# Attention with routed experts on one Trainium2 core: the copy of the product with V moves from VectorE to ScalarE

## The chip, the cores and the metric

One Trainium2 chip, one of its cores. The metric is the device time of one execution in microseconds; the profile comes from one execution recorded on the chip. Names of the engines in the rows: PE is TensorE (PEld its weight loads), DVE is VectorE, ACT is ScalarE, POOL is GpSimd, SP is SyncE, which issues most transfers.

## What is computed

A block of a transformer over four sequences of 1024 tokens of width 256, in float32. The attention has 16 heads of 16 columns each; the softmax runs over all keys, and the causal mask is laid over it afterwards. The second half routes each token to two of eight experts.

```python
x = content                                     # (4, 1024, 256)
n = layernorm(x)
Q, K, V = n @ Wq, n @ Wk, n @ Wv                # 16 heads of 16
alpha = softmax(Q K^T / 4)                      # over all 1024 keys
alpha = where(causal, alpha, 0)
x = x + layernorm(alpha @ V)
n = layernorm(x)
w, idx = top_k(softmax(n @ router), 2); w /= sum(w)
x = x + layernorm(sum over the experts e of w_e * (gelu(n @ w_fc[e]) @ w_proj[e]))
```

## The kernel before, in words

The work falls into a first stage (norm and projections, to about 170 us), the attention (to about 840 us), a tail in which the router's work and the last of the attention are interleaved (to about 900 us), and the experts, which are TensorE's matmuls nearly throughout.

The attention takes the 64 pairs of sequence and head in 16 groups of four (`NGR`, `GH`). Each group has 32 **units** (`U`), and each engine walks through the same sequence of units (`body(p, u, units)`, called by `groups` for p = 2 to 17; the first units run interleaved with the projections). At unit k of pass p an engine does what is due there for group p and what is due for one of the two groups before it; the lists `at_chunk`, `at_piece`, `at_poc`, `at_turn`, `at_norm` and so on, written out by hand with fixed lags, give the unit of each step, and `due` and `live` pick the steps. All engines work in order. The steps are:

- **Pair** (L1224, TensorE): the scores of 128 queries with all 1024 keys into two banks of PSUM. **Reduction** (L1867, VectorE): their negated maximum for each query, over both banks.
- **Corner** (L1041, ScalarE): for half of the pairs the exponentials of the masked part, whose sum belongs in the denominator.
- **Maxima** (GpSimd L803 to L809, TensorE L1418, ScalarE L1030, GpSimd L816): after the eight pairs of a head, GpSimd splits the maxima into three bfloat16 parts, TensorE transposes them, and they become extra rows of Q.
- **Chunk** (L1206, TensorE): the transposed scores less the maxima, 128 keys by up to 512 queries, into one bank. ScalarE takes the exponential (L1023) into SBUF; there are 48 in a group.
- **Burst** or piece (L1252, TensorE): the product of one block of keys with V for the four heads, accumulated in bank 7. The first eight bursts of a group make the half with queries 512 to 1023, the last four the half with queries 0 to 511. The first burst of each half overwrites bank 7 and therefore waits (L1243) until the half before has been copied out (`s_poc`).
- **Copy** (L1840, VectorE; in the diff): the finished half, 128x512 float32, from bank 7 to `po_sb` in SBUF. It is due at unit 2 for the first half and at unit 12 for the second, both two passes after the group's own.
- **Turn** (L1403, TensorE): four 128x128 transposes of that half, two units later. **Normalization** (L1850, L1853, L1858, VectorE): division by the denominator into `yx`, at the same unit, ahead of the unit's reduction.

The banks 0 to 6 are given out in turn to pairs, chunks, maxima and turns by a list computed ahead (`ring_banks`), in the order of the units; before it writes a bank TensorE waits for the last reader of its former content (`ring_free`), which is a reduction, a corner, an exponential, a cast or a normalization.

From pass 6 on, and so for the copies of groups 4 to 13, the norm after the attention is worked on in the same units: statistics on VectorE (`bn_y` at units 7 and 8, `var_y` at 9, `bn_x` at 18 and 19), `root_y` on GpSimd at unit 10 (L782), a scaling by ScalarE (`scale_y`, L1000) at units 12 and 13 and another (`scale_x`, L992) at 26 and 28, and additions on GpSimd (L850). In ScalarE's body `scale_x` and `scale_y` stand first. From pass 16 on the router's work is due in the same manner: ScalarE copies the transposed tokens and the router's result out of their banks (`copy_x2`, L979; `copy_l`, L985), and VectorE chooses and places the experts. Behind its last unit ScalarE loads the table for Gelu (L1088) and begins with the experts (L1094).

Of the kernel before, what the change touches and what calls it, by code (L numbers as in the profile page):

```python
# [5 lines left out]
def sandwich(nc, x_d, wq_d, wk_d, wv_d, router_d, wfc_d, wproj_d, out_d):  # L6
# [41 lines left out]
    with ctx:  # L48
# [371 lines left out]
        def due(at, k):  # L420

            return [(n, x // U) for n, x in enumerate(at) if x % U == k]

        def live(p, back):

            return not isinstance(p, int) or 0 <= p - back < NGR
# [35 lines left out]
        def tail(at, p, k):  # L462

            if not isinstance(p, int) or p < NGR:
                return []
            return [n for n, x in enumerate(at) if x == U * (p - NGR) + k]
# [466 lines left out]
        def _(act):  # L933
# [61 lines left out]
            def scale_y(p, j):  # L995
                m = p - FIRST_LN
                t = 2 * m + j
                if j == 0:
                    act.wait_ge(s_rsy, m + 1)
                nc.scalar.mul(yx[:, t, :], yx[:, t, :], rstd[:, 0, j:j + 1]).then_inc(s_ysc, 1)  # L1000

            def body(p, u, units=range(U)):
                for k in units:
                    if ln_live(p) and k in SCALE_X:
                        scale_x(p, SCALE_X.index(k))
                    if ln_live(p) and k in SCALE_Y:
                        scale_y(p, SCALE_Y.index(k))
                    for i in tail(at_copy_l, p, k):
                        copy_l(i)
                    for n in tail(at_copy_x, p, k):  # L1010
                        copy_x2(*divmod(n, KC))
                    for i in tail(at_gate, p, k):
                        exp_gate(i)
                    for c, back in due(at_chunk, k):
                        if not live(p, back):
                            continue
                        g = p - back
                        bank = bk(ring_bank("chunk", g, c))
                        act.wait_ge(s_ST, NCH * g + c + 1)
                        b, hl = divmod(c, GH)  # L1020
                        q0 = first_query(b)
                        wait_pos(act, s_pv, NBU * g + b - NET + 1)
                        nc.scalar.activation(et_sb[b % NET][:, hl, q0:512], bank[:, q0:512], ACT.Exp).then_inc(s_expB, 1)  # L1023
                    for hl, back in due(at_m, k):
                        if not live(p, back):
                            continue
                        h = GH * (p - back) + hl
                        act.wait_ge(s_mtp, h + 1)
                        wait_pos(act, s_ex, h)
                        nc.scalar.copy(mT[MROW:MROW + MR, :],  # L1030
                                       bk(turn_bank(hl, p - back))[MROW:MROW + MR, 0:P]).then_inc(s_mtc, 1)
                    for x, back in due(at_corner, k):
                        if not live(p, back) or not is_corner(x):
                            continue
                        g, (hl, j) = p - back, divmod(x, QT)
                        i, b = ROWS[j], pair_bank(g, x)
                        if corners(x) == 0:
                            wait_pos(act, s_dt, g - 2)
                        act.wait_ge(s_max, U * g + x + 1)
                        part = ps[:, b:b + 2, :].rearrange("p b n -> p (b n)")[:, (i + 1) * P:N]  # L1040
                        nc.scalar.activation(part, part, ACT.Exp, bias=negmax[:, hl % 2, i:i + 1],  # L1041
                                             accum_out=den_u[:, (u - back) % NSL, hl, i:i + 1]).then_inc(s_crn, 1)
# [475 lines left out]
        def _(dve):  # L1518
# [281 lines left out]
            def body(p, u, units=range(U)):  # L1800
                for k in units:
                    if isinstance(p, int) and p == NGR and k == 0:
                        dve.wait_ge(s_max, QT * NH)
                        dve.wait_ge(s_crn, NCO * NGR)
                        wait_pos(dve, s_expB, LOW_CHUNK)
                        wait_pos(dve, s_mtc, LOW_MAXIMA)
                        wait_pos(dve, s_norm, LOW_TURN)
                        nc.vector.memset(bk(3), 0.0).then_inc(s_bz, 1)
                    for n in tail(at_bn_y, p, k):
                        four_bn_y(n)  # L1810
                    for n in tail(at_var_y, p, k):
                        var_y(four_c0(n), TPC)
                    for n in tail(at_add, p, k):
                        four_add(n)
                    for n in tail(at_bn_x, p, k):
                        four_bn_x(n)
                    for n in tail(at_var_x, p, k):
                        var_x(four_c0(n), TPC)
                    for n in tail(at_scale, p, k):
                        four_scale(n)  # L1820
                    for i in tail(at_choose, p, k):
                        choose(i)
                    for i in tail(at_place, p, k):
                        place(i)
                    if at_tail(AT_TOTALS, p, k):
                        totals_early()
                    if at_tail(AT_TAKE, p, k):
                        take_early()
                    if at_tail(AT_INDEX, p, k):
                        indices_early()  # L1830
                    if at_tail(AT_COPY0, p, k):
                        copy_x(0, 0)
                    for j, back in due(at_poc, k):
                        if not live(p, back):
                            continue

                        g, hf = p - back, HALVES[j]
                        dve.wait_ge(s_pv, NBU * g + (ends[j] + 1))
                        wait_pos(dve, s_T4, 2 * (g - 1) + (j + 1))
                        nc.vector.tensor_copy(po_sb[:, hf * 512:(hf + 1) * 512], bk(7)).then_inc(s_poc, 1)  # L1840
                    for j, back in due(at_norm, k):
                        if not live(p, back):
                            continue
                        g, v, hf = p - back, (u - back) % NSL, HALVES[j]
                        o4 = bk(ring_bank("turn", g, j)).rearrange("p (i h r) -> p i h r", i=HQ, h=GH)
                        sl = slice(HQ * hf, HQ * hf + HQ)
                        dve.wait_ge(s_T4, 2 * g + (j + 1))
                        if hf == 0:
                            dve.wait_ge(s_crn, NCO * (g + 1))
                            nc.vector.tensor_tensor(den_t[:, :, :], o4[:, :, :, DH],  # L1850
                                                    den_u[:, v].rearrange("p h i -> p i h"), ALU.add).then_inc(s_dt, 1)
                            dve.wait_ge(s_dt, g + 1)
                        nc.vector.reciprocal(rden[:, sl, :], den_t[:, :, :] if hf == 0 else o4[:, :, :, DH])\  # L1853
                          .then_inc(s_rc, 1)
                        dve.wait_ge(s_rc, 2 * g + (j + 1))
                        hh, bb = (GH * g) % H, (GH * g) // H
                        dst = yx[:, ds(bb * QT + HQ * hf, HQ), ds(hh * DH, GH * DH)]
                        nc.vector.tensor_tensor(dst.rearrange("p i (h d) -> p i h d", h=GH), o4[:, :, :, 0:DH],  # L1858
                                                rden[:, sl, :].unsqueeze(3).to_broadcast([P, HQ, GH, DH]),
                                                ALU.mult).then_inc(s_norm, 1)  # L1860
                    if live(p, 0):
                        hl, i, b = k // QT, ROWS[k % QT], pair_bank(p, k)
                        dve.wait_ge(s_S, U * p + k + 1)
                        if k % QT == 0:
                            wait_pos(dve, s_sp, 4 * (GH * p + hl - 1))
                            wait_pos(dve, s_crn, HQ * (GH * p + hl - 1))
                        nc.vector.tensor_reduce(negmax[:, hl % 2, i:i + 1], ps[:, b:b + 2, :],  # L1867
                                                AX.XY, ALU.max, negate=True).then_inc(s_max, 1)
                    if ln_live(p) and k in STEADY:
                        steady(p, k)  # L1870
# [182 lines left out]
```

## Time and profile before

| | |
|---|---|
| three runs | 1465.29, 1460.56, 1463.38 us; median 1463.38 |
| the profiled execution | 1459.96 us, of which the profile's span is 1458.2 |
| TensorE busy | 1291.6 us, 89% of the span |
| VectorE busy | 891.1 us, 61% |
| ScalarE busy | 830.6 us, 57% |
| GpSimd busy | 639.6 us, 44% |
| the copies L1840 | 32, together 21.9 us of VectorE |

The shares are over the whole span. The attention and the experts have different limits, so the stretch of the attention, where the 32 copies lie (the first starts at 189.3 us, the last at 896.6), has to be read by itself.

### The profile page before, as it was taken

How to read it: one execution, taken by the hardware profiler on the slowest of the kernel's cores; microseconds unless marked ns; L12 is line 12 of the kernel's file. 1: busy time of each engine (PE TensorE's matmuls, PEld its weight loads, DVE VectorE, ACT ScalarE, POOL GpSimd, SP SyncE). 2: the span in 40 equal slices, each digit the busy share in tenths (PEclk: the TensorE clock that was granted, in tenths of full speed). 3: DMA queues.
4: the chain of work that ended last, by engine and by line, in shares of the span. 5: the costliest groups of instructions: out<-in, count | busy, mean ns of one | idle time of the engine just before them, and what ended most of it. 6: DMA issues, size and time to landing. Idle time of an engine off the chain costs nothing.

```text
span 1458.2 us, 28211 instructions
## 1 busy us (share of the span) xinstructions
PE 1291.6 (89%) x9518; PEld 803.3 (55%) x9519; DVE 891.1 (61%) x1661; ACT 830.6 (57%) x1754; POOL 639.6 (44%) x810
## 2 busy tenths in 40 slices
PE   6788888999889998989888777999999999999990
PEld 3444233333333333333333336999999999999980
DVE  4577899888999999999999878721111111111115
ACT  4666888888888998889988753211111111111114
POOL 3244444544556555565555513333333333333335
PEclk9999999999999999999999999999999999999995
DMA  3765832113331123311351414666666666666647
GB/s 122 170 159 131 269 46 45 22 24 44 45 44 24 23 44 45 44 29 16 44 102 59 145 59 133 180 177 180 181 180 181 181 181 181 181 180 181 181 109 234
DMA packets 100403, 166.81 MB, mean 114 GB/s; under 512 B 12400, under 2 KB 67568, under 8 KB 100304
## 3 DMA queue, kind: packets, MB, share of 16 engines
q1 hardware_dynamic: 86672, 146.87, 37.7%
q0 software_dynamic: 13632, 18.69, 8.1%
q8 instruction: 54, 0.88, 0.3%
q14 instruction: 45, 0.37, 0.1%
HBM read 130.76 MB, written 34.77 MB: 114 GB/s over the span
## 4 chain that ended last, share of the span: by engine, by line
PE 61%; DVE 15%; issue 12%; POOL 5%; ACT 4%; DMA 2%; SPq 0%; POOLq 0%; ACTq 0%; DVEq 0%
PE ps L1356 17%; PE ps L1372 16%; PE ps L1252 10%; DVE negmax L1867 8%; PE ps L1224 7%; PE ps L1206 6%; PE ps L1161 2%; ACT wfc L1023 2%; POOL wfc L929 1%; ACT ps L1041 1%; PE ps L1345 1%; PE ps L1418 1%; POOL mres L805 1%; POOL mparts L809 1%; POOL mparts L803 1%
## 5 line engine op out<-in xcount | busy, mean ns | idle before, releaser
L1867 DVE TENSOR_REDUCE negmax<-ps 128x1 f32<-128x1024 f32 x512 | 603.8, 1216 | 80.8 <-PE ps L1224 78.8
L1023 ACT ACTIVATE wfc<-ps 128x512 f32<-128x512 f32 (+3 forms) x768 | 385.6, 541 | 63.9 <-PE ps L1206 55.9
L1094 ACT ACTIVATE wfc<-ps 128x512 f32<-128x512 f32 x142 | 84.8, 597 | 422.8 <-PE ps L1356 422.8
L1356 PEld LDWEIGHTS ps<-yx,wfc 128*128 128x128 f32 x2272 | 265.3, 192 | 4.1 <-issue 0.8
L1356 PE MATMUL ps<-yx,wfc 128*128 128x128 f32 x2272 | 266.8, 276 | 0.0
L1372 PE MATMUL ps<-arena,wfc 128*128 x1136 | 257.3, 380 | 0.8 <-issue 0.6
L917 POOL DMA_INDIRECT expert_out<-wfc,rt x71 | 112.5, 1584 | 300.9 <-DVE wfc L1798 289.5
L1224 PE MATMUL ps<-arena 96*128 96x512 bf16 x704 | 217.6, 385 | 20.5 <-ACT wfc L1023 8.1
L1041 ACT ACTIVATE ps<-ps,negmax 128x512 f32<-128x512 f32 (+3 forms) x256 | 210.8, 823 | 32.0 <-DVE negmax L1867 30.2
L1372 PEld LDWEIGHTS ps<-arena,wfc 128*128 128x128 f32 x1136 | 210.3, 190 | 27.1 <-issue 1.5
L837 POOL TENSOR_TENSOR wfc<-wfc,causal 128x512 f32<-128x512 f32 x128 | 163.2, 1275 | 139.4 <-ACT wfc L1023 62.7
L1206 PE MATMUL ps<-arena 120*128 120x512 bf16 (+3 forms) x528 | 162.5, 363 | 32.2 <-ACT ps L1041 25.7
L1252 PE MATMUL ps<-wfc 128*16 128x128 f32 (+4 forms) x2304 | 164.8, 386 | 0.9 <-issue 0.9
L1798 DVE TENSOR_SCALAR wfc<-ps,rt 128x256 f32<-128x256 f32 x71 | 34.3, 483 | 203.4 <-PE ps L1372 203.4
L1786 DVE SCALAR_TENSOR_TENSOR rt<-yx,rt 128x1 f32 (+1 forms) x71 | 15.5, 218 | 200.0 <-PE ps L1345 200.0
L1206 PEld LDWEIGHTS ps<-arena 120*128 120x128 bf16 x528 | 45.9, 98 | 147.1 <-ACT ps L1041 52.8
L1224 PEld LDWEIGHTS ps<-arena 96*128 96x128 bf16 x704 | 65.7, 98 | 105.6 <-ACT wfc L1023 28.7
L1224 PE MATMUL ps<-wfc 96*128 96x512 bf16 x320 | 98.2, 380 | 2.3 <-DVE negmax L1867 0.6
L1252 PEld LDWEIGHTS ps<-wfc 128*17 128x17 f32 (+1 forms) x2304 | 63.8, 98 | 60.5 <-issue 49.9
L1206 PE MATMUL ps<-wfc 120*128 120x512 bf16 (+3 forms) x240 | 72.7, 357 | 20.8 <-ACT ps L1041 13.3
L816 POOL TENSOR_TENSOR arena<-mT,dmask 24x1024 bf16<-24x1024 bf16 x44 | 83.3, 1894 | 13.4 <-ACT mT L1030 11.1
L803 POOL TENSOR_TENSOR mparts<-negmax,zero 128x8 bf16<-128x8 f32 x64 | 12.8, 200 | 170.0 <-issue 120.0
(213 smaller groups left out, 1208.4 us busy)
## 6 DMA issues: line engine op xcount, KB each, us to landing
wfc<-in_L_ffn_w_fc SPq DMA_DIRECT2D x71, 1024.0 KB, 5.3
arena<-qk_parts SPq DMA_DIRECT2D x132, 128.0 KB, 5.5
qk_parts<-x SPq DMA_DIRECT2D x32, 384.0 KB, 2.8
arena<-in_L_ffn_w_proj SPq DMA_DIRECT2D x8, 1024.0 KB, 8.2
wfc<-qk_parts SPq DMA_DIRECT2D x60, 128.0 KB, 5.7
expert_out<-rt SPq DMA_DIRECT2D x3, 1408.0 KB, 11.3
yx<-in_L_attn_content SPq DMA_DIRECT2D x8, 512.0 KB, 4.4
x<-in_L_attn_content SPq DMA_DIRECT2D x1, 4096.0 KB, 15.6
```

The lines of the kernel that those rows point to most:

```text
L816: pool.tensor_tensor(qs[(u - back) % NSL][MROW:MROW + MR, hl, :] .rearrange("p (i q) -> p i q", i=QT), mT[MROW:MROW + MR, :].unsqueeze(1). ...
L837: pool.tensor_tensor(md_sb[b % NET], et_sb[b % NET][:, :, q:q + P], causal[:, :].unsqueeze(1).to_broadcast([P, GH, P]), ALU.mult).then_inc ...
L917: pool.indirect_dma_start(out=ys_d, in_=yslot[t % 2], in_offset=None, out_offset=bass.IndirectOffsetOnAxis(ap=tok[:, t:t + 1], axis=0), co ...
L1023: nc.scalar.activation(et_sb[b % NET][:, hl, q0:512], bank[:, q0:512], ACT.Exp).then_inc(s_expB, 1)
L1041: nc.scalar.activation(part, part, ACT.Exp, bias=negmax[:, hl % 2, i:i + 1], accum_out=den_u[:, (u - back) % NSL, hl, i:i + 1]).then_inc(s ...
L1094: nc.scalar.activation(hidT[s][:, 4 * hf:4 * hf + 4, :], bk(1 + hf).rearrange("p (c t) -> p c t", c=4), ACT.Gelu).then_inc(s_ge, 1)
L1206: nc.tensor.matmul(bk(ring_bank("chunk", g, c))[:, q0:512], ks[v][0:MROW + MR, hl, i * P:(i + 1) * P], qs[v][0:MROW + MR, hl, hf * 512 + q ...
L1224: ins = nc.tensor.matmul(bk(pair_bank(p, k) + hf), qs[u][0:SROWS, hl, i * P:(i + 1) * P], ks[u][0:SROWS, hl, hf * 512:(hf + 1) * 512], sta ...
L1252: ins = nc.tensor.matmul(out[32 * hl:32 * hl + rows, q0:q1], lhs, rhs, start=(i == 0 and piece == 0 and n == 0), stop=False, skip_group_ch ...
L1356: ins = nc.tensor.matmul(bk(1 + hf)[:, c * P:(c + 1) * P], w1[s][:, kc * FF + (4 * hf + c) * P:kc * FF + (4 * hf + c + 1) * P], xsT[:, kc, :],
L1372: ins = nc.tensor.matmul(bk(5 + s)[:, 0:D], hidT[s][:, c, :], arena[:, ds(off + c * D, D)], start=(c == 0), stop=(c == FC - 1))
L1867: nc.vector.tensor_reduce(negmax[:, hl % 2, i:i + 1], ps[:, b:b + 2, :], AX.XY, ALU.max, negate=True).then_inc(s_max, 1)
```

## The change

ScalarE copies each finished half instead of VectorE. The step stands at the same units as before, with the same two waits (for the product of that half, `s_pv`, and for the transposes of the half of the same kind in the group before, which read `po_sb`, `s_T4`) and raises the same semaphore. In VectorE's body it stood ahead of the normalization and the unit's reduction. In ScalarE's body it stands behind `scale_x` and `scale_y` and ahead of the router's copies, the unit's exponentials, the cast of the maxima and the corner.

```diff
@@ ScalarE's body @@
                     if ln_live(p) and k in SCALE_X:
                         scale_x(p, SCALE_X.index(k))
                     if ln_live(p) and k in SCALE_Y:
                         scale_y(p, SCALE_Y.index(k))
+                    for j, back in due(at_poc, k):
+                        if not live(p, back):
+                            continue
+
+                        g, hf = p - back, HALVES[j]
+                        act.wait_ge(s_pv, NBU * g + (ends[j] + 1))
+                        wait_pos(act, s_T4, 2 * (g - 1) + (j + 1))
+                        nc.scalar.copy(po_sb[:, hf * 512:(hf + 1) * 512], bk(7)).then_inc(s_poc, 1)
                     for i in tail(at_copy_l, p, k):
                         copy_l(i)
@@ VectorE's body @@
-                    for j, back in due(at_poc, k):
-                        if not live(p, back):
-                            continue
-
-                        g, hf = p - back, HALVES[j]
-                        dve.wait_ge(s_pv, NBU * g + (ends[j] + 1))
-                        wait_pos(dve, s_T4, 2 * (g - 1) + (j + 1))
-                        nc.vector.tensor_copy(po_sb[:, hf * 512:(hf + 1) * 512], bk(7)).then_inc(s_poc, 1)
                     for j, back in due(at_norm, k):
```

## Rows read from the trace of the kernel before

**Rows 1.** The page's chain that ended last, shares by engine.
```profile
PE 61%; DVE 15%; issue 12%; POOL 5%; ACT 4%; DMA 2%; SPq 0%; POOLq 0%; ACTq 0%; DVEq 0%
```

**Rows 2.** Table by stretch: PE, PEld, DVE, ACT, POOL busy (instructions), clock, DMA share, GB/s.
```profile
384.00:800.00 416.00, 372.32 (x3031) 137.00 (x3030) 381.30 (x470) 371.44 (x812) 231.22 (x351) 1.00 0.26 43
...
840.00:880.00 40.00, 31.55 (x331) 14.98 (x331) 30.25 (x196) 24.04 (x52) 8.72 (x8) 0.91 0.17 58
```

**Rows 3.** Groups of instructions: count, busy us, mean ns, idle before, its releaser.
```profile
L1840 DVE COPY wfc<-ps 128x512 f32<-128x512 f32 x32 | 21.9, 686 | 6.2 <-PE ps L1252 6.2
```

**Rows 4.** Timeline at the copy of unit 2: start, us, operation, count, [idle before <-releaser].
```profile
460.49 0.69 DVE L1840 COPY wfc<-ps 128x512 f32<-128x512 f32 x1 [0.30 <-PE ps L1252]
460.55 0.60 PE L1224 MATMUL ps<-wfc 96*128 96x512 bf16 x2
460.75 1.36 ACT L1023 ACTIVATE wfc<-ps 128x384 f32<-128x384 f32 x3 [0.19 <-PE ps L1206]
...
461.19 2.35 DVE L1867 TENSOR_REDUCE negmax<-ps 128x1 f32<-128x1024 f32 x2
...
462.44 0.77 ACT L1041 ACTIVATE ps<-ps,negmax 128x640 f32<-128x640 f32 x1 [0.33 <-DVE negmax L1867]
```

**Rows 5.** One line's instructions, ns least/median/most, first and last start.
```profile
L979 ACT COPY x2T<-ps x16: 579/592/592, 821.6 to 916.6; 128x512 f32<-128x512 f32 x16
```

**Rows 6.** Timeline at the copy of unit 12, in a group with the norm.
```profile
472.37 0.60 PE L1224 MATMUL ps<-wfc 96*128 96x512 bf16 x2
472.89 0.41 PE L1252 MATMUL ps<-wfc,vone 128*17 128x128 f32 x8
...
474.36 0.68 DVE L1840 COPY wfc<-ps 128x512 f32<-128x512 f32 x1
474.57 0.51 ACT L1000 ACTIVATE yx<-yx,rstd 128x256 f32<-128x256 f32 x1 [0.34 <-POOL rstd L782]
474.73 0.60 PE L1224 MATMUL ps<-wfc 96*128 96x512 bf16 x2
...
474.99 0.58 ACT L1023 ACTIVATE wfc<-ps 128x512 f32<-128x512 f32 x1
475.26 1.05 PE L1252 MATMUL ps<-wfc 128*17 128x512 f32 x8
475.47 0.50 ACT L1000 ACTIVATE yx<-yx,rstd 128x256 f32<-128x256 f32 x1
...
476.60 0.63 PE L1403 MATMUL ps<-ident,wfc 128*128 128x128 f32 x4
477.26 0.18 DVE L1850 TENSOR_TENSOR den_t<-ps,den_u 128x16 f32<-128x16 f32 x1
```

**Rows 7.** Timeline behind it; and L1000's idle time before it (us, times).
```profile
480.52 0.20 POOL L803 TENSOR_TENSOR mparts<-negmax,zero 128x8 bf16<-128x8 f32 x1 [3.76 <-DVE negmax L1867]
...
481.62 0.23 PE L1418 MATMUL ps<-identb,mparts 128*24 128x128 bf16 x1
...
  POOL rstd L782: 3.0, 9
```

**Rows 8.** Timeline at the copy of unit 12, in a group before the norm.
```profile
248.36 1.69 ACT L1023 ACTIVATE wfc<-ps 128x512 f32<-128x512 f32 x3
250.38 0.88 ACT L1041 ACTIVATE ps<-ps,negmax 128x768 f32<-128x768 f32 x1 [0.34 <-DVE negmax L1867]
...
251.40 0.17 DVE L1850 TENSOR_TENSOR den_t<-ps,den_u 128x16 f32<-128x16 f32 x1
```

**Rows 9.** Timeline of the tail, group 14, copy of unit 12.
```profile
841.33 0.69 DVE L1840 COPY wfc<-ps 128x512 f32<-128x512 f32 x1
...
842.12 1.05 PE L1252 MATMUL ps<-wfc 128*17 128x512 f32 x8 [0.91 <-issue]
```

**Rows 10.** Timeline of the tail's end: Gelu's table load, the last turn.
```profile
888.33 1.28 ACT L1088 ACT_TABLE_LOAD   x1
...
897.37 0.66 PE L1403 MATMUL ps<-ident,wfc 128*128 128x128 f32 x4 [0.27 <-DVE wfc L1840]
```

## The prediction

> **What bounds the kernel now.** I read the chain of waits first [rows 1]: TensorE's own work is 61% of it, VectorE's 15%, ScalarE's 4%, so a move between the two latter matters only where one of them holds TensorE. The table by stretch [rows 2] then says how near they are: from 384 to 800 us VectorE is busy 381.30 of 416 us, TensorE 372.32, ScalarE 371.44, and the shares decide nothing. The copies' own group [rows 3] gives 0.69 us for one and 6.2 us of VectorE's idle time ahead of all 32, put down to the product that they copy. The code puts two into every group of heads, one at unit 2 (queries 512 to 1023, below "copy 0") and one at unit 12 ("copy 1"). So I read the timeline around one of each, then a group before the layer norm's work begins, then the tail. Where I say how many read alike, I compared all 16.
>
> **Copy 0, all groups [rows 4].** VectorE has been idle for 0.30 us when the product ends, copies from 460.49 to 461.18, and starts its next reduction at 461.19. That reduction wants both matmuls of the pair that TensorE starts at 460.55, and these end at 460.55 + 0.60 = 461.15. So the copy lies wholly in the wait for the pair, and VectorE gains 0.04 us at most without it. ScalarE is free at about 460.5 and would next start an exponential at 460.75, when its chunk arrives. With the copy in front, which holds its queue for 0.48 us (below), that one starts at 460.98, 0.23 us late; it and the two behind it then run into the 0.33 us that ScalarE waits for VectorE at 462.44. The copy ends at 461.09, before TensorE's next burst wants bank 7 (461.79 in the timeline). The 14 steady groups agree to 0.02 us. Sum: 0. Without that cover it is 0.23 a group.
>
> **What one copy costs ScalarE.** Its own 512-column copy out of a bank, L979, takes 0.59 us from start to end [rows 5]. The queue is held for less, since the next operation starts before that end: between two starts around a 512-column exponential lie 0.48 us (474.99 and 475.47, [rows 6]), and three in a row take 1.69 [rows 8], which makes (1.69 - 0.59) / 2 = 0.55. I take 0.48, the case with nothing to wait for, and 0.59 for the result.
>
> **Copy 1 in the groups with the norm's work [rows 6].** Here VectorE is behind: its copy follows two reductions without a gap, at 474.36, and ends at 475.04. The next two reductions could each start 0.60 us earlier. But the normalization after them, at 477.26, waits for the four transposes that TensorE starts at 476.60 and ends at 477.22, and TensorE comes to these in program order, behind the first burst of the next group at 475.26; that burst overwrites bank 7 and so waits for this very copy. What counts is when the copy ends. On ScalarE it stands behind the scaling L1000, which starts at 474.57 after 0.34 us of waiting for GpSimd. What followed L1000 started at 474.99; the copy takes that place and ends at 474.99 + 0.59 = 475.58, 0.54 later than today. Today's margin: the burst at 475.26 starts 0.53 after its pair (474.73), that at 472.89, which waits for no copy, 0.52 after its pair (472.37), so today's wait costs nothing; and in the tail, where a burst does wait, it starts 0.10 after the copy's end (842.02 to 842.12, [rows 9]), so that 475.26 - 0.10 - 475.04 = 0.12 us are spare. TensorE slips by 0.54 - 0.12 = 0.42, ScalarE's queue by 0.48, and the normalization, though VectorE is free, by TensorE's 0.42. Is it given back? Behind the normalization VectorE runs four reductions without a gap; the second ends a head, GpSimd's split of the maxima has waited 3.76 us for it at 480.52, and TensorE's transposition of the maxima at 481.62 waits for GpSimd [rows 7]. All four engines hang on that chain, so none stands still where the slip could vanish: it stays. Nine groups have the wait before L1000 (3.0 us, 9 times, [rows 7]); at 0.42 to 0.48 each they give 3.8 to 4.3, and I take 4.0. In the tenth, GpSimd is early and ScalarE would end the copy 0.08 us later than VectorE does, within the 0.12 spare: 0.1 at most.
>
> **Copy 1 in the four groups before [rows 8].** Without L1000 ScalarE would copy from 248.36 to 248.95, before VectorE's end at 249.22, but TensorE's burst isn't held by it. The 0.48 us of queue go into the wait of 0.34 us at 250.38 and another of 0.32 behind it. The normalization at 251.40 is held by a reduction, and the transposes would allow 251.35: -0.05 each, -0.2 together.
>
> **The tail.** In the last group but one [rows 9] VectorE is in the router's work and copies from 841.33 to 842.02, 1.9 us after the product's end; TensorE has idled 0.91 us when its burst starts at 842.12. ScalarE would be free at 839.63 and done at 840.22, and the burst could follow its chunks at about 841.15: -0.97. The small copy for the router behind it is late by 0.48, just when TensorE wants it. In the last group copy 0 delays one operation of VectorE from 877.99 to 878.13: -0.14. At the very last copy TensorE waits 0.27 us for VectorE [rows 10], and on ScalarE that copy could run from 895.16, the product's end, to 895.75: -0.27. ScalarE is in order there too: its table load for Gelu, 1.28 us at 888.33 with a 0.20 us activation behind it, is queued behind the copy, so Gelu starts at 897.2 instead of 894.6. The product that needs it starts at 898.87 (898.6 with the gain) and covers this by 0.8 us; without the cover it would cost up to 2.6. Sum: -0.97 - 0.14 - 0.27 = -1.4. The experts' stage behind it is TensorE's own work and passes this on.
>
> **The sum.** +4.0 + 0.1 - 0.2 - 1.4 = +2.5 us. The profiled execution took 1459.96 us (span 1458.2), 3.4 less than the median of the three runs. I put the difference on the median: 1463.38 + 2.5 = 1465.9.
>
> **Rivals.**
> (1) ScalarE's time is on the path in every group. For it: ScalarE is busy 371 of 416 us [rows 2] and hands TensorE its banks back. Against: it still waits 0.33 us behind copy 0 and 0.34 behind copy 1 of the early groups. In full it is 28 copies x 0.48 = 13.4, less 1.4 in the tail: +12.0, 1475.4. In part, copy 0's 0.23 in 14 groups on top of my sum, it is +5.7, 1469.1. It turns on whether a bank that ScalarE gives back 0.23 us later is the one that TensorE wants next.
> (2) VectorE's relief reaches the path: 14 copies 1 x 0.60 = 8.4 and the tail's 1.4, -9.8, 1453.6. For it: behind copy 1 VectorE runs without a gap for some 9 us in 10 of the 14 groups. Against: the normalization can't start before the transposes. It decides only if ScalarE's copy ends by 475.16, so that nothing else slips, and the transposes aren't what the normalization waits for.
> The Trainium skill ("Perfetto Trace Analysis", Optimizing Scalar/DVE Operations) says that if VectorE is saturated, offloading some work to ScalarE may make sense. VectorE is 92% busy here, and this rule gives rival 2.
> (3) TensorE's granted clock is 0.91 in 840 to 880 us [rows 2], against 1.00 before; a tail shifted by a few us may meet the slow part otherwise, some 2 us either way.
> (4) Each change between exponential and copy loads a table: 32 x 1.28 = 41 us at least. L979 stands between exponentials in the tail with no load beside it, so this is nearly excluded.
>
> **How the numbers follow.** My forecast, with its own range of 1462 to 1469.5, has 0.55; rival 1 in full or part 0.27; rival 2 in full or part 0.13; rival 3 is inside the ranges; rival 4 0.01; 0.04 are left for what I don't see. 0.3% of the time, about what a measurement of this kernel can tell from no change, is 4.4 us. The forecast lies inside that except for its upper edge; rival 1 lies outside but for its mildest forms. So slower 0.34, within 0.54, faster 0.12. The range goes from 1458.5 (the tail's gain without the slip, with 2 us of clock and 1.5 of scatter) to 1474 (most of rival 1).
>
> **What the profile after will show.** If right: the first burst behind copy 1 starts 0.95 us after its pair instead of 0.53 in nine groups, and 0.53 to 0.55 in the other five; ScalarE's wait of 0.33 us at copy 0 shrinks to 0.1 and the reduction at unit 2 starts as late after its pair as now; a group with the norm's work takes 0.4 us longer; TensorE's 0.91 us in the tail are gone. Wrong would be: groups longer by 0.9 us or more (rival 1), shorter groups (rival 2), table loads among the exponentials (rival 4), or Gelu holding back the first expert.

## The result and the profile after

The changed kernel takes 1466.99 us (median of 20 runs, 1462.72 to 1470.42) against 1461.96 us before (median of 20, 1456.5 to 1465.29): ratio 1.0035, interval 1.0025 to 1.0044. It is 5 us slower, a little more than the 4.4 that I called telling from no change; I had forecast +2.5. The profiled execution took 1466.62 us (span 1464.8), 6.7 more than the profiled execution of the kernel before, so the single pair of traces shows somewhat more than the medians do.

The page of the changed kernel, part 1 (busy us, share, instructions):

```profile
PE 1294.8 (88%) x9518; PEld 804.2 (55%) x9519; DVE 872.7 (60%) x1629; ACT 842.6 (58%) x1786; POOL 640.7 (44%) x810
```

VectorE gave away 18.4 us of busy time in 32 instructions, ScalarE took 12.0 in 32 (1754 before). So there isn't one table load more. The Trainium skill ("ScalarE: Activation LUTs", Table sets: the hidden batching unit) says that copy belongs to every set, and the trace agrees. The copies' own line in the changed kernel, and what waited behind them:

```profile
L1015 ACT COPY wfc<-ps x32: 565/586/597, 189.6 to 902.7; 128x512 f32<-128x512 f32 x32
  PE ps L1260: 7.9, 4
```

A copy takes 0.59 us, as L979 had promised [rows 5]; its own wait for the product is 7.9 us in four cases together, all of them in the tail.

**Copy 0**, timeline of the changed kernel, to be laid beside [rows 4]:

```profile
462.72 0.59 ACT L1015 COPY wfc<-ps 128x512 f32<-128x512 f32 x1
462.79 0.60 PE L1232 MATMUL ps<-wfc 96*128 96x512 bf16 x2
463.20 1.16 ACT L1031 ACTIVATE wfc<-ps 128x384 f32<-128x384 f32 x3
...
463.42 2.36 DVE L1867 TENSOR_REDUCE negmax<-ps 128x1 f32<-128x1024 f32 x2 [1.01 <-PE ps L1232]
...
464.68 0.77 ACT L1049 ACTIVATE ps<-ps,negmax 128x640 f32<-128x640 f32 x1 [0.32 <-DVE negmax L1867]
```

The reduction starts 0.63 us after its pair; before it was 0.64. VectorE now idles 1.01 us there where it idled 0.30 and copied. ScalarE's first exponential comes 0.22 late (0.41 after the pair, not 0.20), but the three take 1.16 and not 1.36, since the later two had been waiting for their chunks. Its wait in front of the corner is the same to 0.01 (0.32, before 0.33). In the steady groups copy 0 costs and gives nothing. In the tail, where the router's copies stand behind it, it is otherwise (below).

**Copy 1, group 6**, timeline of the changed kernel beside [rows 6]:

```profile
476.82 0.51 ACT L1000 ACTIVATE yx<-yx,rstd 128x256 f32<-128x256 f32 x1 [0.35 <-POOL rstd L782]
476.97 0.60 PE L1232 MATMUL ps<-wfc 96*128 96x512 bf16 x2
477.24 0.57 ACT L1015 COPY wfc<-ps 128x512 f32<-128x512 f32 x1
...
477.90 1.05 PE L1260 MATMUL ps<-wfc 128*17 128x512 f32 x8 [0.34 <-issue]
478.19 0.51 ACT L1000 ACTIVATE yx<-yx,rstd 128x256 f32<-128x256 f32 x1
...
479.33 0.63 PE L1411 MATMUL ps<-ident,wfc 128*128 128x128 f32 x4
...
480.00 0.18 DVE L1850 TENSOR_TENSOR den_t<-ps,den_u 128x16 f32<-128x16 f32 x1 [1.05 <-PE ps L1411]
```

The burst starts 0.93 us after its pair (before 0.53), the forecast 0.95. VectorE waits 1.05 us for the transposes: what the move saved it is waiting time. And one number that I hadn't foreseen: the transposes start 1.43 after the burst, before 1.34, in a group without L1000 (copy at 248.6) 1.21. Something other than the burst holds them, by 0.1 more than before.

**A group's length** I read from the first transposes of group 9 to those of group 10, a stretch at full clock in every kernel shown. Before (first two rows) and changed:

```profile
599.31 0.60 PE L1403 MATMUL ps<-ident,wfc 128*128 128x128 f32 x4
643.86 0.60 PE L1403 MATMUL ps<-ident,wfc 128*128 128x128 f32 x4
```

```profile
603.02 0.60 PE L1411 MATMUL ps<-ident,wfc 128*128 128x128 f32 x4
648.08 0.60 PE L1411 MATMUL ps<-ident,wfc 128*128 128x128 f32 x4
```

44.55 and 45.06: 0.51 us longer. The pattern of banks repeats every three groups, and compared group by group at equal clock (groups 4, 6, 9, 10, 11, 12, and 13 by its eighth bursts, since the transposes of group 14 already belong to the tail) it is 0.51 or 0.52 each time; groups 0, 1 and 3 are 0.01 to 0.03 shorter. Ten groups make +5.1 to +5.2 us in the steady part, where I had +3.9.

**The clock.** The table by stretch shows TensorE's granted clock at half, its lower level of 1.2 GHz, in a few short stretches. Those of the changed kernel from group 0 to the experts, but for the one at 300 us that both have:

```profile
436.60:440.00 3.40, 3.40 (x15) 0.69 (x12) 2.87 (x3) 2.10 (x6) 1.45 (x5) 0.51 0.00 0
518.50:521.90 3.40, 3.40 (x30) 1.52 (x19) 2.44 (x6) 2.21 (x6) 3.17 (x4) 0.51 1.09 135
839.40:853.00 13.60, 11.28 (x85) 4.75 (x85) 7.08 (x44) 6.22 (x14) 0.85 (x1) 0.50 0.15 43
876.90:880.30 3.40, 3.40 (x34) 1.18 (x38) 3.15 (x16) 1.24 (x3) 0.62 (x1) 0.51 1.03 411
894.00:900.80 6.80, 3.16 (x35) 2.48 (x36) 6.60 (x37) 0.20 (x1) 2.53 (x3) 0.51 0.96 298
```

and of the kernel before:

```profile
559.00:562.40 3.40, 3.40 (x30) 1.55 (x30) 3.02 (x7) 2.21 (x5) 3.06 (x6) 0.50 1.00 152
832.10:835.50 3.40, 3.36 (x31) 1.93 (x31) 2.77 (x10) 1.64 (x4) 1.81 (x2) 0.50 0.26 77
866.20:873.00 6.80, 6.11 (x52) 3.06 (x53) 5.49 (x29) 1.84 (x4) 1.30 (x1) 0.50 0.75 302
886.70:893.50 6.80, 3.74 (x38) 3.06 (x39) 6.61 (x37) 1.69 (x3) 2.52 (x3) 0.50 0.94 304
```

A stretch of 3.4 us lengthens its group by 0.8 to 1.1 in these two kernels (group 5 is 47.09 long in the changed kernel with one and 46.03 in group 11, which has the same banks, without), and by up to 1.5 in others of the runs below. So the profiled pair's 6.7 us are: steady part 6.1, of it 5.1 for the slip and 1.0 for one half-clock stretch more; the tail, from the last matmul of group 14's eighth burst (821.73 and 828.03) to the experts' first second product (898.87 and 905.65), 77.62 against 77.14, +0.5 with 6.8 us more at half clock; 0.2 ahead of the groups; the rest, -0.1, after them.

### The profile page after: what moved, and what is told of

It is laid out like the page before. It is cut to its first block, busy times and chain, and to the rows that moved or that the text cites. A ratio compares the mean times of both kernels' runs of the same rounds, so it can differ in the third digit from the quotient of the medians.

```text
span 1464.8 us, 28211 instructions
## 1 busy us (share of the span) xinstructions
PE 1294.8 (88%) x9518; PEld 804.2 (55%) x9519; DVE 872.7 (60%) x1629; ACT 842.6 (58%) x1786; POOL 640.7 (44%) x810
## 4 chain that ended last, share of the span: by engine, by line
PE 60%; DVE 13%; issue 13%; POOL 7%; ACT 5%; DMA 2%; SPq 0%; POOLq 0%; ACTq 0%; DVEq 0%
PE ps L1364 17%; PE ps L1380 16%; PE ps L1260 9%; PE ps L1232 7%; DVE negmax L1867 6%; PE ps L1214 5%; PE ps L1169 2%; ACT wfc L1031 2%; POOL wfc L929 1%; ACT ps L1049 1%; PE ps L1353 1%; PE ps L1426 1%; POOL arena L816 1%; POOL mres L805 1%; POOL mparts L809 1%
```

## The experiments

Ratios are to the kernel before, run on the same chip beside each. Three kernels (e_queue, e_queue_half, e_gate) have one execution each, and of them only the lengths in the trace are used.

**ScalarE's queue alone (e_queue).** VectorE copies as before; in groups 4 to 13 ScalarE does a useless copy where the changed kernel has the real one.

```diff
                     if ln_live(p) and k in SCALE_Y:
                         scale_y(p, SCALE_Y.index(k))
+                    if ln_live(p) and k == 12:
+                        nc.scalar.copy(rt[:, 512:1024].rearrange("p (a b) -> p a b", a=4),
+                                       ident[:, :].unsqueeze(1).to_broadcast([P, 4, P]))
```

> The kernel before, VectorE copies; ScalarE makes an additional 512-column copy, of a constant in SBUF into scratch, right behind the first scaling of the norm in the ten groups 4 to 13, where the changed kernel has its copy. Theory 1 (both the late copy, by 0.42, and ScalarE's queue, by 0.48, lie on the path, and the larger one counts, since the bank of the transposes comes back from an exponential of ScalarE's): each of the ten groups is 0.45 to 0.52 us longer although the burst behind the copy starts as before, 0.53 us after its pair. Theory 2 (only the end of the copy that holds the burst matters): the ten groups are 0 to 0.1 us longer.

One execution, 1466.22 us. Timeline at copy 1 of group 9, and the group's length by its first transposes:

```profile
613.22 0.68 DVE L1843 COPY wfc<-ps 128x512 f32<-128x512 f32 x1
...
613.59 0.60 PE L1227 MATMUL ps<-wfc 96*128 96x512 bf16 x2
613.85 0.60 ACT L1009 COPY rt<-ident 128x512 f32<-128x512 f32 x1
614.12 1.05 PE L1255 MATMUL ps<-wfc 128*17 128x512 f32 x8
...
615.24 1.07 ACT L1026 ACTIVATE wfc<-ps 128x512 f32<-128x512 f32 x2
615.97 0.63 PE L1406 MATMUL ps<-ident,wfc 128*128 128x128 f32 x4 [0.48 <-ACT wfc L1026]
...
616.63 0.17 DVE L1853 TENSOR_TENSOR den_t<-ps,den_u 128x16 f32<-128x16 f32 x1 [0.47 <-PE ps L1406]
```

```profile
601.97 0.60 PE L1406 MATMUL ps<-ident,wfc 128*128 128x128 f32 x4
647.03 0.60 PE L1406 MATMUL ps<-ident,wfc 128*128 128x128 f32 x4
```

The burst is on time (0.53 after its pair), and yet the group takes 45.06 us, as long as in the changed kernel. The row of L1406 says why: the transposes wait for an exponential (they start 1.85 after the burst, and 0.40 + 1.43 is what the changed kernel has from the burst's old place). By the list of banks (`RING_USER`) their bank was last held, in each of the groups 0 to 14, by chunk 6 of the next group, and its exponential is the third operation behind the copy's place (chunk 5, the second L1000, chunk 6). Theory 1 holds.

**Half of it (e_queue_half).** The same with 256 columns (`a=2`, `rt[:, 512:768]`).

> The kernel before with an additional copy of 256 columns, not 512, behind the first scaling on ScalarE in the ten groups 4 to 13. Theory 1 (the transposes wait for ScalarE's queue one for one): the ten groups are longer by the queue time of such an operation, 0.27 us as against 0.51 with 512 columns. Theory 2 (the wait moves in steps, or the copy's end decides): 0 or the same 0.5.

One execution, 1466.30 us. 604.58 to 649.43 for the same two rows: 44.85. From the start of the added copy to the start of what follows it are 0.29 us here (616.45 to 616.74) and 0.51 in e_queue (613.85 to 614.36): +0.30 for 0.29 us of queue, +0.51 for 0.51. One for one.

**The copy's end alone (e_gate).** VectorE copies, in groups 4 to 13 behind the reduction of unit 12; the waits and the copy in the moved loop are as before.

```diff
@@ VectorE's body, at_poc @@
+                        if late(p - back, j):          # j == 1 and 4 <= group < 14
+                            continue
@@ behind nc.vector.tensor_reduce(negmax ...) @@
+                    for j, back in due(at_poc, k):
+                        if not live(p, back):
+                            continue
+                        if not late(p - back, j):
+                            continue
...
```

> The kernel before, VectorE copies, but in groups 4 to 13 the second copy comes behind the reduction of unit 12 and not ahead of it. ScalarE's queue is untouched; the copy ends about 1.14 us later (476.18 instead of 475.04). Theory 1 (the end of the copy holds the burst once the 0.12 us of margin are used up, and the transposes and the normalization hang on the burst): the burst starts 1.02 later, 1.55 us after its pair, and each of the ten groups is 0.9 to 1.05 us longer. Theory 2 (only ScalarE's queue is on the path there): 0 to 0.2 us longer.

One execution, 1472.56 us. Timeline at copy 1 of group 9:

```profile
618.34 0.60 PE L1228 MATMUL ps<-wfc 96*128 96x512 bf16 x2
619.10 0.68 DVE L1884 COPY wfc<-ps 128x512 f32<-128x512 f32 x1
...
619.88 1.05 PE L1256 MATMUL ps<-wfc 128*17 128x512 f32 x8 [0.95 <-issue]
...
621.10 0.60 PE L1407 MATMUL ps<-ident,wfc 128*128 128x128 f32 x4
```

The burst is 1.54 after its pair, as expected, and the copy's end does hold it. But the transposes follow it in 1.22 us instead of 1.34, and the groups are only 0.71 (three of them) to 0.86 us longer, not 1.01. Theory 2 falls, theory 1 in its size: of a later burst, some 0.15 to 0.3 is given back. From this I conclude, without a run that delays the copy by just 0.42, that the changed kernel's late burst would by itself have cost less than 0.42; the queue's 0.5 is the larger and sets the length.

**The copy ahead of the scaling (e_ahead).** The two steps exchanged in ScalarE's body; what stands in the loop is unchanged.

```diff
+                    for j, back in due(at_poc, k):
...
                     if ln_live(p) and k in SCALE_Y:
                         scale_y(p, SCALE_Y.index(k))
-                    for j, back in due(at_poc, k):
...
```

> The changed kernel with one step exchanged in ScalarE's body: the copy stands ahead of the scaling of the norm, L1000, not behind it. Theory 1 (in the ten groups with the norm the loss is that the copy ends late, being queued behind the wait of 0.35 us for GpSimd and the scaling, and that ScalarE's queue is then 0.48 us longer): the copy ends before 0.5 us after the product's end plus its own 0.59, the first burst behind it starts 0.53 us after its pair as in the kernel before, ScalarE's 0.34 us of waiting take the copy in, and each of these groups is 0.05 to 0.15 us longer than before, not 0.52; whole time 0 to +1 us against before, 4 to 5 us under the changed kernel. Theory 2 (ScalarE's time is on the path wherever it lies): groups stay 0.4 to 0.5 us longer, ratio 1.003.

Ratio 1.0007 (0.9996 to 1.0018), 1461.55 against 1460.29 us. Its rows of the transposes:

```profile
600.31 0.60 PE L1411 MATMUL ps<-ident,wfc 128*128 128x128 f32 x4
644.89 0.60 PE L1411 MATMUL ps<-ident,wfc 128*128 128x128 f32 x4
```

44.58 us, +0.03: ScalarE's wait of 0.34 us for GpSimd takes in most of the copy. Exchanging two steps takes back nearly all of the loss in these groups.

**Only the groups with the norm (e_norm), all but the tail (e_steady), the changed kernel again (e_full), only the tail (e_tail), one copy of it (e_tail_one).** The same edit in all: both bodies keep the step, and a condition says whose it is.

```diff
+        def on_act(g, j):
+            return 4 <= g < NGR - 2          # e_norm
+            return g < NGR - 2               # e_steady
+            return g >= NGR - 2              # e_tail
+            return g == NGR - 2 and j == 1   # e_tail_one
@@ ScalarE's body @@
+                        if not on_act(p - back, j):
+                            continue
@@ VectorE's body, where the step was before @@
+                        if on_act(p - back, j):
+                            continue
```

> ScalarE makes the copies of groups 4 to 13 alone, VectorE those of the first four groups and of the tail. Theory 1 (the steady slip of 0.52 us a group and the tail's gain of 1.4 to 1.9 us add up to the change): groups 4 to 13 are 0.52 us longer, the tail gains nothing, so the whole is 5.1 us over before, 1.5 to 2 over the sum of both parts; ratio 1.0035, and not below the changed kernel's. Theory 2 (the tail's gain doesn't survive when the tail comes later, so that the change's +5 is the steady part alone): the same time as the changed kernel, ratio 1.0035, with a tail as long. The two differ in the stretch from burst 7 of group 13 to the experts' first second product: longer than the changed kernel's by 1 us or more under theory 1, as long under theory 2, at equal time of half clock.

> The changed kernel again, on the chip and beside the runs of the kernels below. Theory 1 (steady slip 5.1 us, tail's gain 1.4 to 1.9): ratio 1.0025 to 1.0035, and 0.9990 of the kernel whose tail stays on VectorE. Theory 2 (the tail's gain doesn't survive in the changed kernel): ratio 1.0035, the same as that kernel.

> ScalarE makes the copies of groups 0 to 13, VectorE those of the last two groups: the changed kernel without its tail. Theory 1: 1.4 to 1.9 us over the changed kernel beside it (ratio to before 1.0035 to 1.0048). Theory 2: the same as the changed kernel.

> ScalarE makes only the four copies of the last two groups, VectorE the other 28. Theory 1 (the tail gives back 1.4 us, of it 0.97 at the copy of unit 12 in group 14): the whole time is 1.0 to 1.5 us below the kernel before, ratio 0.9990 to 0.9993, TensorE's idle time of 0.91 us before that burst is gone, and the changed kernel's loss in the steady groups is then more than its +5.0. Theory 2 (in the tail something else holds the chain, so the gain is absorbed): ratio 1.000, and the start of the experts stands as far behind the last steady group as before. Both: group to group times of groups 0 to 13 as before, but for stretches of half clock.

> The kernel before with one single copy on ScalarE, that of unit 12 in group 14, for which TensorE waited 0.91 us. Theory 1 (this one is two thirds of the tail's gain): TensorE's wait of 0.91 us is gone, VectorE's of 1.95 us before the normalization shrinks by as much, whole time 0.9 to 1.0 us below before. Theory 2 (absorbed behind it): the wait is gone, but the experts start as late; ratio 1.000.

| kernel | median, before | ratio | from group 14 to the experts, us (of it at half clock) |
|---|---|---|---|
| e_norm | 1465.49, 1459.53 | 1.0030 (1.0018 to 1.0042) | 76.16 (23.9) |
| e_full | 1465.37, 1460.53 | 1.0026 (1.0015 to 1.0038) | 77.34 (23.9) |
| e_steady | 1464.53, 1460.53 | 1.0026 (1.0013 to 1.0039) | 76.12 (23.9) |
| e_tail | 1458.53, 1460.29 | 0.9987 (0.9977 to 0.9997) | 75.26 (13.7) |
| e_tail_one | 1460.05, 1460.53 | 1.0002 (0.9988 to 1.0016) | 75.11 (17.1) |
| before, changed | | | 77.14 (17.1), 77.62 (23.9) |

In e_norm the groups are 0.48 us longer, and with these copies alone on ScalarE the kernel has the changed kernel's time: the loss sits in these ten groups (a part of e_norm's time may be the clock's, whose trace has six half-clock stretches in the steady part). The tail divides the theories. By itself it seems to gain: e_tail is 1.8 us faster in the pair of medians, and its interval just excludes no change, in one of nine kernels compared. But e_full and e_steady, on one chip, differ in nothing but the tail and have the same ratio: in the changed kernel a gain from the tail isn't seen. That favours theory 2 and doesn't settle it, since each of the two ratios is only known to about 1.8 us either way and the gain looked for was 1.4.

The traces show what the clock does to it. In e_steady the half-clock stretch behind unit 8 of the tail lasts 10.2 us, in e_full and in the changed kernel 13.6 (839.20 to 852.80 and 839.40 to 853.00), and the burst that I wanted 1 us earlier lies in it. In e_tail it is 3.4 long (833.2 to 836.6) and over before that burst. What the longer stretch costs can be read from e_ahead, since the exchanged scaling has no place in the tail, and so its tail is the changed kernel's, step by step. There the stretch is 6.8 us long (835.9 to 842.7) and ends before the burst. Up to the last burst of group 14 both take the same time (19.30 and 19.31 us behind its eighth, to 842.48 and 846.31). Then e_ahead:

```profile
845.28 1.05 PE L1260 MATMUL ps<-wfc 128*17 128x512 f32 x8
...
846.50 0.60 PE L1411 MATMUL ps<-ident,wfc 128*128 128x128 f32 x4
```

and the changed kernel:

```profile
850.42 1.91 PE L1260 MATMUL ps<-wfc 128*17 128x512 f32 x8
...
852.67 0.74 PE L1411 MATMUL ps<-ident,wfc 128*128 128x128 f32 x4
```

From that last burst to the transposes are 4.02 us in e_ahead and 6.36 in the changed kernel: with the same instructions, the half clock costs 2.3 us just there, more than the whole gain that I had booked. Why the stretch is longer in one than in the other is open. And one and the same tail takes 74.86 us in e_scale_late (13.7 at half clock), 76.34 in e_ahead (17.1), 77.62 in the changed kernel and 77.92 in e_late_tail (27.3), so that no single pair of traces shows the tail's own gain or loss.

The tail's own mechanism was smaller than forecast too. e_tail_one, timeline at the copy of unit 12 in group 14:

```profile
840.73 0.59 ACT L1021 COPY wfc<-ps 128x512 f32<-128x512 f32 x1
841.20 0.30 ACT L989 COPY rt<-ps 128x128 f32<-128x128 f32 x1
...
841.59 0.63 PE L1288 MATMUL ps<-ident,yx 128*128 128x128 f32 x4 [0.77 <-issue]
...
842.73 1.05 PE L1266 MATMUL ps<-wfc 128*17 128x512 f32 x8
...
844.58 0.18 DVE L1866 TENSOR_TENSOR den_t<-ps,den_u 128x16 f32<-128x16 f32 x1 [2.06 <-PE ps L1417]
```

The 0.91 us in front of the burst are gone, but TensorE now idles 0.77 in front of the router's transposes, before 0.28: they write the bank that the small copy L989 reads, and that stands behind the big one. The burst is 0.49 us earlier against the group, not 0.97, and VectorE's wait in front of the normalization, 1.95 before, didn't shrink. The whole time didn't change (1.0002), as theory 2 has it.

And copy 0 isn't free in the tail, where I had put it at nothing. In group 14 ScalarE's small copy L979 for the router stands behind it, and TensorE, which didn't wait there before, waits for that one (changed kernel):

```profile
829.56 0.63 PE L1282 MATMUL ps<-ident,yx 128*128 128x128 f32 x4 [0.99 <-ACT x2T L979]
```

The transposes then start 4.72 us behind the eighth burst, before 3.78: 0.94 later, in every kernel that has this copy on ScalarE. It is taken up again within the group: the next group's first burst comes 20.88 us behind that eighth burst in e_tail and 20.93 in e_tail_one, where VectorE makes this copy. In group 15 the same happens once more (4.76 against 3.98 before and 4.21 in e_tail_one), where I had booked a gain of 0.14.

**The transposes one unit earlier (e_turn).** e_ahead with

```diff
-        at_turn = [x + 2 for x in at_poc]
-        at_norm = list(at_turn)
+        at_turn = [at_poc[0] + 2, at_poc[1] + 1]
+        at_norm = [x + 2 for x in at_poc]
```

> As the one before it, and the four transposes of the second half come one unit earlier (unit 13, ahead of the burst that overwrites bank 7), the normalization stays at unit 14. Theory 1 (with the copy gone VectorE could be 0.60 us ahead at the normalization, and only the transposes keep it from that): the normalization starts as soon as the reduction ends, up to 0.5 us earlier, and each group of the 14 gets 0.2 to 0.5 us shorter: ratio 0.996 to 0.998. Theory 2 (VectorE's relief isn't worth anything, since the banks that ScalarE gives back hold TensorE): the same as the kernel with the copy ahead of the scaling, ratio 1.000, or above it since TensorE waits for the copy 0.2 to 0.3 us at unit 13.

Ratio 1.0038 (1.0026 to 1.0050), 1466.36 against 1460.29. Both theories miss. At full clock the groups with the norm take 44.99 us each; before, 44.55, 45.28 and 45.51 in turn, 45.11 on average: 0.1 shorter, not 0.2 to 0.5. What makes the kernel slower is, by its trace, the clock: seven half-clock stretches in the steady part where the kernel before has two, each of them a group of 46.1 to 46.4 us. VectorE's 0.60 us brought next to nothing even with the transposes out of the way. The edit isn't a clean one, though: it also changes the list of banks, so that the transposes' bank was last held by the pair of unit 10 and all groups have one pattern, and a part of the difference may be the banks'.

**The scalings behind the exponentials (e_scale_late; e_late_tail with the copies of groups 0 to 13 on VectorE).**

```diff
+        SCALE_LATE = (13, 14)
-                    if ln_live(p) and k in SCALE_Y:
-                        scale_y(p, SCALE_Y.index(k))
                     for j, back in due(at_poc, k):
@@ behind the unit's exponentials @@
+                    if ln_live(p) and k in SCALE_LATE:
+                        scale_y(p, SCALE_LATE.index(k))
```

> The changed kernel, ScalarE makes all copies, but the two scalings of the norm go behind the unit's exponentials, at units 13 and 14, out of the way of the copy and of the exponential of chunk 6 whose bank the four transposes take over. Theory 1 (that exponential is what held the transposes, before as well, where they started 0.35 us behind their chunk and not 0.23 as in the groups without the norm): groups 4 to 13 are 0.1 to 0.15 us shorter than before, the tail gains 1.4 to 1.9, the whole is 2.5 to 3.5 us below before, ratio 0.9978 to 0.9983. Theory 2 (ScalarE's total work in these units counts, not its order): groups 0.4 to 0.5 longer, ratio 1.002 to 1.003.

> The scalings of the norm behind the exponentials, as in the kernel with late scalings, but VectorE keeps the copies of groups 0 to 13, ScalarE has only those of the tail. Theory 1 (in groups 4 to 13 the order on ScalarE alone is what counts, VectorE's 0.60 us are worth nothing): the groups are as long as in the kernel with late scalings and all copies on ScalarE, 44.39 to 45.22 us. Theory 2 (with the transposes no longer held by ScalarE, VectorE's relief becomes worth something): the groups are 0.1 to 0.2 us longer than in that kernel. Either way the whole time is 2 to 4 us below before, ratio 0.997 to 0.9985.

e_scale_late 0.9996 (0.9984 to 1.0007), e_late_tail 0.9995 (0.9984 to 1.0006). The first transposes of groups 9 and 10, first e_scale_late, then e_late_tail:

```profile
598.84 0.60 PE L1412 MATMUL ps<-ident,wfc 128*128 128x128 f32 x4
643.23 0.60 PE L1412 MATMUL ps<-ident,wfc 128*128 128x128 f32 x4
```

```profile
597.88 0.60 PE L1418 MATMUL ps<-ident,wfc 128*128 128x128 f32 x4
642.38 0.60 PE L1418 MATMUL ps<-ident,wfc 128*128 128x128 f32 x4
```

44.39 and 44.50 against 44.55, and in both kernels the transposes follow the burst by 1.21 us, as in the groups without the norm: with the scaling out of its way, that exponential no longer holds them. Over the three bank patterns (at full clock 45.21, 45.22, 44.39 and 45.07, 44.96, 44.50) they average 44.94 and 44.84, 45.11 before: the order on ScalarE is worth 0.17 to 0.27 us a group, and whose queue the copy stands in is worth 0.10 at most, in VectorE's favour. Theory 1 of both in the groups. In the whole time neither shows the 2 to 4 us that they should add up to; the interval reaches down to 2.3 only. Where the rest went isn't shown. The scatter between executions of one kernel is 6 us here, and a half-clock stretch more or less is about 1 of them. Faster than the kernel before beyond its interval is e_tail alone.

## Why the prediction was right or wrong

The direction was right and the time lies in the range, but the size of the change was not: +2.5 forecast, +5.0 measured, and the outcome to which I gave 0.54, a change too small to tell, isn't the one that came. That the forecast of 1465.9 is only 1.1 us from the measured 1466.99 is in part luck: 1.4 us of it come from the median of three runs before that I built on, 1463.38, where twenty runs give 1461.96.

- **Copy 0 costs nothing:** right to 0.01 us in the steady groups; only the place where ScalarE absorbs it was another, its waits for chunks and not the one before the corner. In the tail it delays the transposes, by 0.94 us in group 14.
- **ScalarE's copy takes 0.59 us and 0.48 of its queue:** 586 ns, and 0.47 to 0.48 to the next start; 0.51 to 0.52 us of group length.
- **The burst slips by 0.42:** 0.40 measured. **But the term built on it was mis-sized:** nine groups at 0.42 to 0.48 and one at 0.1, +4.1, where the trace has ten at 0.51 to 0.52, +5.1 to +5.2. I saw what the transposes wait for in TensorE's program order (the burst) and took the 0.48 of ScalarE's queue for a second upper end. I didn't look up who had their bank. The group that I called exempt, group 8, wasn't of another kind either: its ScalarE didn't wait for GpSimd only because the half-clock stretch at 559 us lay in it. In e_tail_one, whose steady part is the same program and has no stretch there, all ten wait:

```profile
  POOL rstd L786: 3.4, 10
```

  e_queue shows that it is the queue that counts, and e_gate that a later burst is partly given back.
- **The slip isn't given back later:** right, it adds up group by group, and all four engines move together.
- **Groups before the norm -0.05 each:** -0.02.
- **The tail -1.4:** this is the step that failed. Some gain seems to exist by itself (e_tail), in the changed kernel none is seen (e_full and e_steady). The largest part was 0.49 and not 0.97: I wrote that the small copy is late "just when TensorE wants it" and yet gave it no price, and it is what the router's transposes wait for. Copy 0's part, -0.14 in group 15 and nothing in group 14, was a delay of 0.5 to 0.8 and of 0.94; the 0.94 is taken up again within the group, and what becomes of the other isn't shown. And at half clock the tail loses 2.3 us around the very burst that was to gain (e_ahead against the changed kernel). The last copy did gain its 0.27: its turn starts as soon as the matmuls in front of it allow (904.49, those from 902.60 to 904.65). But the table load behind it (903.34) isn't covered by 0.8 us, as I had worked out; Gelu now ends last in front of the experts' second product, a sign of being wrong that I had named, in small:

```profile
905.65 1.56 PE L1380 MATMUL ps<-arena,wfc 128*128 x6 [0.35 <-ACT wfc L1102]
```

  Before, TensorE idled 0.63 us at this place without it, so the wait of 0.35 needn't have cost anything.
- **Rival 1** asks for 0.9 us a group: not so, the two copies of a group behave differently. **Rival 2** is refuted on both sides: VectorE waits 1.05 us longer in front of the normalization, and where ScalarE doesn't hold the transposes (e_turn, e_late_tail against e_scale_late) its 0.60 us still give 0.1 or less. The Trainium skill ("Perfetto Trace Analysis", Optimizing Scalar/DVE Operations) says that with a saturated VectorE offloading some work to ScalarE may make sense; here, at 92% busy, the measurement is against it: the share was high, but in front of one copy the engine had waited already and behind the other it was about to. **Rival 3**, the clock, weighed about 1 us in the steady part of the profiled pair and 2.3 us at one place of the tail between two kernels whose tail is the same. **Rival 4:** no table load.

The sum of what the traces show, 5.1 for the steady part and nothing seen for the tail, is near the measured 5.0, whose interval is 3.7 to 6.4 us; it would also hold a tail's gain of 1 us or a stretch of half clock more. It was +2.5 in the forecast because the one loss was taken 1.2 too small and a gain of 1.4 was booked that isn't seen.

## What to carry to other kernels

An operation moved to another engine costs there what stands behind it in that engine's queue, up to the first operation whose result frees a bank or a buffer that a third engine wants: look up the last holder of each buffer and not only the consumer of the moved result. The place within the queue counted for more than the engine: two steps exchanged took back 0.48 of 0.51 us a group. What a step costs has to be read anew wherever its neighbours in the queue change: the same copy 0 was free in the steady groups and held TensorE for 0.99 us in the tail. And an engine at 92% busy isn't the bound if its wait lies directly before or after the work that is taken off.

## What the runs showed of the hardware that I hadn't expected

TensorE's granted clock falls to half in short stretches also in a part where it is busy 90% of the time, and from kernel to kernel they move and multiply: in the steady part two before, three in the changed kernel, six in e_norm, seven in e_turn, one in e_scale_late. The changed kernel has them at nearly equal times in both of its profiles (436.6 and 518.5 us in the first, 436.4 and 518.3 in the second), yet one and the same steady part has one at 559.0 us in the kernel before and at 707.0 in e_tail_one. Each costs its group 0.8 to 1.5 us, which is as much as the effects that this study was after.
